# Attention on one core: expansions and output lifted out of PSUM by ScalarE, low parts and gating on GpSimd, mask pass of 64 rows

### What is the reference?

```python
qe = einsum('hbtd,hde->hbte', q, Wq_exp)     # six expansions of each query, ke likewise
qe = qe * mask[..., None]                    # a token's unused experts are zero
attn = softmax(einsum('rbqhd,rbkhd->rbhqk', qe, ke) / D ** 0.5, axis=-1)
o = einsum('rbhqk,rbkhd->rbqhd', attn, ve)
o = einsum('rbthd,rbth->bthd', o, rw)        # mixed by the routing weights
o = o * silu(g)                              # gate
```

### What does the change do?

ScalarE copies each expansion a second time, from PSUM to SBUF (whole), and copies the output from PSUM to SBUF (raw_o). GpSimd makes Y from whole and X, and gates raw_o; VectorE does neither any more. GpSimd gets a second place per tile, which opens when the mixture that precedes the tile's first maxima is done; the gate, one mask product and one Y go there. The expansion of SHARED comes before that of AB. The mask pass reads 64 rows of each half, zeros beyond the four filled ones, and the Y product is the last of the three, with its wait.

```diff
+        whole = [m.sb(f"whole{n}", [P, T]) for n in two]
+        raw_o = m.sb("raw_o", [P, T])
...
-        EXPANDED = (1, 2)
+        EXPANDED = (2, 1)
...
-                for half in two:
-                    ch.link(nc.gpsimd.memset(sel[p][half * DH:half * DH + NSEL, :].bitcast(F32), 0.0))
+                for x in (sel[p], veil[p]):
+                    ch.link(nc.gpsimd.memset(x[:, :].bitcast(F32), 0.0))
...
+            def beside_first_maxima(u, t, first):
+
+                if not first:
+                    pool.wait_ge(mixed_ready, u * TT + t - 1)
+
+            def rest(p, u, n):
+
+                pool.wait_ge(qh_ready, u * 2 + EXPANDED[n])
+                pool.wait_ge(whole_ready, u * 2 + EXPANDED[n])
+                nc.gpsimd.tensor_tensor(Y[p][:, n, :], whole[n][:, :], X[p][:, n, :].bitcast(F32), ALU.subtract
+                                        ).then_inc(ql_ready, 1)
+
+            def gate(i, p, u):
+                pool.wait_ge(o_lifted, u + 1)
+                pool.wait_ge(vg_full[p], (i + 1) * 32)
+                pool.wait_ge(o_free[p], i * 16 + 16)
+                nc.gpsimd.tensor_tensor(o[p][:, :], raw_o[:, :], sg[p][:, :], ALU.mult).then_inc(o_ready, 1)
...
 
             def step(i, p, u, first):
                 if left(u) >= 1:
+                    beside_first_maxima(u, 0, first and p == 0)
+                    choose(i + p, 1 - p, u + 1, 1)
                     beside_maxima(u, 0)
                     choose(i + p, 1 - p, u + 1, 2)
                 masked_sums(u, 0)
+                if not first:
+                    beside_first_maxima(u, 1, False)
+                    gate(i - 1, p, u - 2)
                 if left(u) >= 1:
                     beside_maxima(u, 1)
                     low_keys(i + p, 1 - p, u + 1)
                 masked_sums(u, 1)
-                for j in two:
-                    if left(u) >= 2:
-                        beside_maxima(u, 2 + j)
-                        choose(i + 1, p, u + 2, j)
-                    masked_sums(u, 2 + j)
+                if left(u) >= 2:
+                    beside_maxima(u, 2)
+                    choose(i + 1, p, u + 2, 0)
+                masked_sums(u, 2)
+                if left(u) >= 1:
+                    beside_first_maxima(u, 3, False)
+                    rest(1 - p, u + 1, SHARED)
+                    beside_maxima(u, 3)
+                    rest(1 - p, u + 1, AB)
+                masked_sums(u, 3)
 
             for j in range(3):
                 choose(0, 0, 0, j)
             low_keys(0, 0, 0)
-            for j in two:
-                choose(0, 1, 1, j)
+            rest(0, 0, SHARED)
+            rest(0, 0, AB)
+            choose(0, 1, 1, 0)
             every_unit(pool, step)
+            for p in two:
+                gate(U // 2 - 1, p, U - 2 + p)
...
                     if t == 0:
-                        pe.wait_ge(ql_ready, u * 2 + EXPANDED[n])
-                    terms = [(X, KK), (Y, KK), (X, KL)]
-                    if n == AB:
-                        for j in two:
-                            rows = slice(j * DH, j * DH + NSEL)
-                            if not (first and t == 0):
-                                pe.wait_ge(probs_ready, (u * TT + t) * 4 - 3 + j)
-                            nc.tensor.matmul(ps_score[n][:, j, :], sel[p][rows, cols], veil[p][rows, :], start=True, stop=False)
+                        pe.wait_ge(qh_ready, u * 2 + EXPANDED[n])
+                    terms = [(X, KK), (X, KL), (Y, KK)] if n == SHARED else [(sel, veil), (X, KK), (X, KL), (Y, KK)]
                     for r, (x, y) in enumerate(terms):
+                        if t == 0 and x is Y:
+                            pe.wait_ge(ql_ready, u * 2 + EXPANDED[n])
                         for j, half in enumerate(halves):
-                            if n == SHARED and r == 0 and not (first and t == 0):
-                                pe.wait_ge(probs_ready, (u * TT + t) * 4 - 1 + j)
-                            last = nc.tensor.matmul(ps_score[n][:, j, :], x[p][half, n, cols], y[p][half, :],
-                                                    start=(n == SHARED and r == 0), stop=(r == 2))
+                            if r == 0 and not (first and t == 0):
+                                pe.wait_ge(probs_ready, (u * TT + t) * 4 - 3 + 2 * n + j)
+                            weights = x[p][half, cols] if x is sel else x[p][half, n, cols]
+                            last = nc.tensor.matmul(ps_score[n][:, j, :], weights, y[p][half, :], start=(r == 0),
+                                                    stop=(r == len(terms) - 1))
                     last.then_inc(qk_done, 1)
...
-                    for j in two:
-                        expand_ab(i + p, 1 - p, u + 1, j)
+                    expand_ab(i + p, 1 - p, u + 1, 0)
+                    expand_shared(1 - p, u + 1)
                 scores(i, p, u, 1, first)
                 if not first:
                     turn(bu, 3, False)
                 if left(u) >= 1:
+                    expand_ab(i + p, 1 - p, u + 1, 1)
                     expand_ab(i + p, 1 - p, u + 1, 2)
-                    expand_shared(1 - p, u + 1)
...
+                if not first_unit(u):
+                    act.wait_ge(ql_ready, u * 2 - 2 + EXPANDED[n])
                 act.wait_ge(exp_done, u * 2 + EXPANDED[n])
                 nc.scalar.copy(X[p][:, n, :], ps_exp[n][:, :]).then_inc(qh_ready, 1)
+                nc.scalar.copy(whole[n][:, :], ps_exp[n][:, :]).then_inc(whole_ready, 1)
+
+            def lift(u, first):
+
+                act.wait_ge(pv_done, u + 1)
+                if not first:
+                    act.wait_ge(o_ready, u)
+                nc.scalar.copy(raw_o[:, :], ps_o[:, :]).then_inc(o_lifted, 1)
...
+                if not first_pair:
+                    lift(u - 2, isinstance(u, int) and u == 2)
                 weigh_first(u, 0)
                 softmax(u, 1, first)
                 if not first:
                     take_turned(u - 1, 3, 1 - p, False)
                 if left(u) >= 1:
-                    take(1 - p, u + 1, AB, first)
+                    take(1 - p, u + 1, SHARED, first)
                 weigh_first(u, 1)
                 softmax(u, 2, first)
                 take_turned(u, 0, p, first_pair)
                 if left(u) >= 1:
-                    take(1 - p, u + 1, SHARED, first)
+                    take(1 - p, u + 1, AB, first)
...
-            def rest(p, u, n):
-
-                dve.wait_ge(qh_ready, u * 2 + EXPANDED[n])
-                V.tensor_tensor(Y[p][:, n, :], ps_exp[n][:, :], X[p][:, n, :].bitcast(F32), ALU.subtract).then_inc(ql_ready, 1)
...
-            def gate(i, p, u):
-                dve.wait_ge(pv_done, u + 1)
-                dve.wait_ge(vg_full[p], (i + 1) * 32)
-                dve.wait_ge(o_free[p], i * 16 + 16)
-                V.tensor_tensor(o[p][:, :], ps_o[:, :], sg[p][:, :], ALU.mult).then_inc(o_ready, 1)
-
             def step(i, p, u, first):
-                first_pair, first = first, first and p == 0
-
-                def between(t):
-                    if t == 0 and not first_pair:
-                        gate(i - 1, p, u - 2)
-                    if t == 2 and left(u) >= 1:
-                        rest(1 - p, u + 1, AB)
-                    if t == 3 and left(u) >= 1:
-                        rest(1 - p, u + 1, SHARED)
```

More of the change, by code:

```diff
@@ L691, in attention @@
             "exp_done", "qh_ready", "ql_ready", "qk_done", "nmax_ready", "probs_ready", "ez_ready"))
+        whole_ready, o_lifted = m.sem("whole_ready"), m.sem("o_lifted")
         tz_ready, z_ready, inv_ready, cf_ready, first_ready, raw_ready, mix = (m.sem(n) for n in (
@@ L862, in expand_shared @@
                 if not first_unit(u):
-                    pe.wait_ge(ql_ready, u * 2)
+                    pe.wait_ge(qh_ready, u * 2 - 1)
+                    pe.wait_ge(whole_ready, u * 2 - 1)
                 nc.tensor.matmul(ps_exp[SHARED][:, :], Wx[p][:, 0, :], q[p][:, :], start=True, stop=True).then_inc(exp_done, 1)
@@ L870, in expand_ab @@
                     if not first_unit(u):
-                        pe.wait_ge(ql_ready, u * 2 - 1)
+                        pe.wait_ge(qh_ready, u * 2)
+                        pe.wait_ge(whole_ready, u * 2)
                 pe.wait_ge(masked_ready, u * 3 + j + 1)
@@ L913, in values @@
                     if not first:
-                        pe.wait_ge(o_ready, u)
+                        pe.wait_ge(o_lifted, u)
                 for c in (2 * part, 2 * part + 1):
@@ L942, in step @@
                     values(bi, bp, bu, first_unit(bu), 1)
-            for j in range(3):
+            expand_ab(0, 0, 0, 0)
+            expand_shared(0, 0)
+            for j in (1, 2):
                 expand_ab(0, 0, 0, j)
-            expand_shared(0, 0)
             every_unit(pe, step)
@@ L1019, in _ @@
             keys(0, 0, 0, True)
-            for n in two:
+            for n in (SHARED, AB):
                 take(0, 0, n, True)
```

(29 more changed lines are left out.)

### What did one profiled run look like?

One profiled execution on the slowest core, in us unless ns is written; L12 is line 12 of the kernel. 1 busy time (PEld: TensorE's weight loads), 2 busy tenths in 40 slices (PEclk: granted clock), 3 DMA queues, 4 the chain that ended last, 5 costly groups with the idle time before them and its releaser, 6 DMA issues. The chain is left out here.

```text
span 2884.7 us, 33937 instructions
## 1 busy us (share of the span) xinstructions
PE 2476.0 (86%) x10156; PEld 1654.2 (57%) x10156; DVE 1790.2 (62%) x2651; ACT 1231.6 (43%) x2450; POOL 1002.5 (35%) x1004
## 2 busy tenths in 40 slices
PE   7999949999999995981999997469898866699889
PEld 5788724444444443861888885335444315588767
DVE  4320239999999995651655553669988986311133
ACT  3222038888888884221555553643222113211121
POOL 0102034444444432535000001348988984110010
PEclk9999969999999997975999998689999998899979
DMA  5263344334433324846677773734444535200021
GB/s 183 77 182 116 97 104 113 106 103 111 115 103 108 109 74 117 307 156 229 232 229 230 233 230 122 235 117 162 173 151 150 177 126 182 66 22 22 11 99 66
DMA packets 269652, 399.91 MB, mean 139 GB/s; under 512 B 33392, under 2 KB 116352, under 8 KB 269536
## 3 DMA queue, kind: packets, MB, share of 16 engines
q1 hardware_dynamic: 234848, 347.64, 38.2%
q10 hardware_dynamic: 28704, 33.08, 3.4%
q0 software_dynamic: 5984, 17.73, 1.8%
HBM read 304.09 MB, written 94.31 MB: 138 GB/s over the span
## 5 line engine op out<-in xcount | busy, mean ns | idle before, releaser
L977 ACT ACTIVATE attn_probs<-attn_ps_score,attn_nmax 128x512 f32<-128x512 f32 x512 | 342.6, 673 | 18.0 <-DVE attn_nmax L1052 18.0
L2456 PE MATMUL scan_ps_o<-scan_qs,scan_sel 128*128 128x512 f32 x512 | 266.3, 639 | 82.6 <-DVE scan_qs L2400 81.0
L2418 DVE TENSOR_TENSOR_SCAN scan_st<-scan_ps_dec,scan_kv 128x512 f32<-128x512 f32 x256 | 305.9, 1209 | 10.0 <-POOL scan_kv L2370 9.9
L2456 PEld LDWEIGHTS scan_ps_o<-scan_qs,scan_sel 128*128 128x128 f32 x512 | 89.6, 195 | 230.8 <-DVE scan_qs L2400 151.0
L1066 DVE SCALAR_TENSOR_TENSOR attn_mixed<-attn_probs,attn_cf,attn_mixed 128x512 f32<-128x512 f32 x256 | 192.6, 752 | 9.0
L818 POOL TENSOR_TENSOR attn_masked<-attn_spread,attn_q 128x512 f32<-128x512 f32 x96 | 121.7, 1269 | 181.5 <-DVE attn_nmax L1052 163.8
L1041 DVE TENSOR_REDUCE attn_raw<-attn_ps_score 128x2 f32<-128x1024 f32 x128 | 156.0, 1219 | 28.8 <-PE attn_ps_score L896 28.3
L896 PE MATMUL attn_ps_score<-attn_KK,attn_X 64*128 64x512 f32 x512 | 171.4, 475 | 0.0
L2370 POOL TENSOR_TENSOR scan_kv<-scan_vb,gla_gk 128x512 f32<-128x512 f32 x128 | 160.6, 1275 | 12.3 <-DMA scan_vb<-gv 5.4
L891 PE MATMUL attn_ps_score<-attn_veil,attn_sel 4*128 4x512 f32 x256 | 125.2, 501 | 44.6 <-ACT attn_probs L977 19.0
L2370 POOL TENSOR_TENSOR scan_kv<-scan_vb,scan_gk 128x512 f32<-128x512 f32 x128 | 158.9, 1271 | 2.4 <-DVE scan_st L2418 2.4
(11 more groups left out here) (435 smaller groups left out, 6654.1 us busy)
## 6 DMA issues: line engine op xcount, KB each, us to landing
scan_vb<-gv SPq DMA_DIRECT2D x256, 256.0 KB
moe_raw<-in_L_ffn_gating SPq DMA_DIRECT2D x92, 512.0 KB
attn_spread<-rows SPq DMA_DIRECT2D x64, 384.0 KB
moe_raw<-in_L_ffn_linear SPq DMA_DIRECT2D x46, 512.0 KB, 5.4
rows_x<-out_zeros SPq DMA_DIRECT2D x23, 512.0 KB, 8.2
moe_xb<-rows_x SPq DMA_DIRECT2D x23, 512.0 KB, 6.3
rows_y<-moe_y ACTq DMA_DIRECT2D x23, 512.0 KB, 6.4
sg<-proj_tile SPq DMA_DIRECT2D x32, 256.0 KB, 2.0
```

Of the source, the lines that this page charges most:

```text
L977: nc.scalar.activation(probs[b][:, at_j, :], ps_score[n][:, j, :], ACT.Exp, bias=nmax[b][:, at_j:at_j + 1], accum_out=Z[b][:, at_j:at_j + ...
L2418: V.tensor_tensor_scan(st[r][:, :], ps_dec[n % 2][:, :], kv[r][:, :], 0.0, ALU.mult, ALU.add).then_inc(st_ready, 1)
L2456: nc.tensor.matmul(ps_o[w][:, :], sel[:, P - GPH - GPH * d:2 * P - GPH - GPH * d], qs[i % RING][:, :], start=(d == 0), stop=(d == HALF - 1 ...
```

### How long did it take before?

| What | Value |
|---|---|
| Time, median | 2886.59 us |
| Profiled execution: its own time, and its span | 2886.44 us, 2884.7 us |
| Busy over the span: TensorE, VectorE, ScalarE, GpSimd | 2476.0, 1790.2, 1231.6, 1002.5 us |
| Stretch 404 to 1106 us (attention): TensorE, VectorE, ScalarE, GpSimd busy | 672.60, 674.10, 565.04, 307.30 us |
| Granted TensorE clock in that stretch | 0.99 |
| Exponential L977 (ScalarE), 512 of them | mean 673 ns |
| Maxima L1041 (VectorE), AB and SHARED, 128 of each | mean 1219 and 1223 ns |
| Mixture step L1066 (VectorE), 256 of its second form | mean 752 ns |
| Mask product L818 (GpSimd), 96 | mean 1269 ns |
| Masked sum L829 (GpSimd), 128 | mean 516 ns |

### Did it help?

The edit hardly moved the run time (-0.41%).

The changed kernel takes 2876.38 us (median of six runs, 2873.41 to 2882.28); the kernel before takes 2889.23 us in the runs beside it. The ratio is 0.9959, with a 95% interval from 0.9941 to 0.9976: faster by about 12 us, where 40 were forecast, and above the range of 2832 to 2872 us.

The account below looks back on a forecast made before the run. VectorE was taken to set the pace of three attention tiles in four, another loop once freed. Gains of 36 + 13 less 5 and 4 gave 40 us, so 2847 us, range 2832 to 2872 us.

Parts of the forecast that it names:

- The three tiles that give a piece away fall from 5.61 to 5.23 us, 36 us in all: Attention tiles 0, 2 and 3 of 32 units: without VectorE's moved piece another loop ends last, gaining about 36 us.
- 64 rows in the mask pass shorten the loop by 0.1 us a tile, 13 us: Second mask pass on TensorE: first product starts sooner, perhaps 0.1 us gained in each of 128 tiles, 13 us.
- GpSimd's pieces of 1.27 us nearly fit beside maxima of 1.22 us: GpSimd's second place per tile: its pieces nearly fit beside VectorE's maxima; no cost for it in the sum.
- If GpSimd overruns, the masked sums come late and the reciprocal waits: Strongest way to slower: GpSimd overruns into VectorE's mixture, 0.6 us in each of 96 tiles, 58 us, 2905 us.
- ScalarE becomes a second limit, 5 us: ScalarE's extra copy in three tiles of four leaves some 5.0 us of work per tile; 5 us taken back.
- First Y and last gate cost 4 us once: The first Y and last gate run serially on the slower engine, costing some 4 us once.

### Why the forecast had the right side and the wrong size

The forecast was a gain of 40 us; about 12 came. The main cause of the missing 28 us is that GpSimd's gate waits for ScalarE's late copy of the output in tile 1 and so pushes the low part of the keys into VectorE's mixture, which is stretched from 2.28 to 3.44 us. Tile 1 took 6.21 us, where tile 0 took 5.06: 30 x (6.21 - 5.06) = about 34 us in the 30 of 32 units whose tile 1 shows it. That is more than the missing 28 us, because other steps of the forecast brought more than they were given. With the copy alone made earlier the kernel took 2841.2 us, and with the gate alone moved to the next tile 2848.7 us, against 2876.38 us for the change as it was made.

- *The three tiles that give a piece away fall from 5.61 to 5.23 us, 36 us in all.* Near enough: they fell to 5.06, 5.11 and 5.33 us (5.18 without four units of a low clock, below), mask pass included. With the mask pass put back to 4 rows tiles 0 and 2 took 5.28 and 5.25 us, so that the moved piece alone is worth some 0.3 us in these two.
- *64 rows in the mask pass shorten the loop by 0.1 us a tile, 13 us.* Right in kind, somewhat small. With 4 rows put back alone the kernel took 2896.85 us, about 18 us more than with 64, some 6 us of it from more tiles at a low clock; tiles 0 and 2 became 0.21 and 0.14 us longer. Behind the second mask pass of 4 rows the first product starts 0.43 us later; behind one of 64 rows it starts 0.01 us later. The Trainium skill, "TensorEngine Tiling (Array Packing)", section "Tiling Modes", says that changing the tiling mode drains TensorE. The trace, which labels the passes 4*128 and 64*128, agrees with such a drain, at about 0.4 us here; no run shows the drain itself.
- *GpSimd's pieces of 1.27 us nearly fit beside maxima of 1.22 us.* This is the step that failed: the sum put the gate's wait and the overrun at nothing, and they cost about 34 us. The lengths were right (1.27 to 1.32 us), and two such pieces do fit in one tile when both start on time: with the copy made earlier tile 1 took 5.10 us. What was not followed is when the gate's input is there: ScalarE's copy stood last in a row of three pieces, ended at 910.09 us, and the place had opened at 908.31. The sum asked only whether ScalarE could absorb the copy, not who waits for it.
- *If GpSimd overruns, the masked sums come late and the reciprocal waits.* This was the forecast's way to a slower kernel. The overrun came, by far the most of it in tile 1, and its price was looked for in the wrong place. The reciprocal's waits stayed at 0.3 us in the whole run; the mixture steps themselves became longer while GpSimd worked beside them.
- *ScalarE becomes a second limit, 5 us.* Not seen as a limit: with the gate alone moved and ScalarE's program unchanged, tiles 0 and 1 took 5.06 and 5.05 us. A small cost came in another way in tile 3: Y of AB waits 0.35 us for its copy, and the first mixture step beside it takes 0.92 us instead of 0.74.
- *First Y and last gate cost 4 us once.* The first maxima came no later (402.70 against 403.02 us), since the mask rows arrive last there (TensorE waits 17.47 us for their DMA). From the last first maxima to the end of the last gate it took 1111.21 - 1091.33 = 19.9 us against 1118.19 - 1101.21 = 17.0 us: 2.9 us more.
- *Not foreseen:* TensorE's granted clock fell in tile 3 of four units (0.60 and then 0.50 over 3.7 us of the one read); those tiles took some 1.05 us more each, 4 us together. Tile 0 of unit 1 took 7.57 us at a clock of 0.58, against 5.15 us at 0.87 before.

Why a mixture step and not a maximum suffers: the mixture reads both its inputs from SBUF, the maxima read PSUM. Beside a gate of 1.30 us the maxima kept their 1.22 us. The Trainium skill, "SBUF — State Buffer", section "SBUF: two separate sides", says that VectorE and GpSimd share a port pair under an exclusive lock, and that a VectorE instruction with two SBUF inputs contends there with a GpSimd instruction that reads SBUF. The trace agrees that both are slowed: the mixture grew by 1.16 us, and GpSimd's own piece from 1.27 to 1.74 us. No run here shows the lock itself.

### What carries over to other kernels?

When work is moved to an engine that must work in gaps of another, check two times for each piece: how long it lasts, and when its last input is ready against when the gap opens. A piece that fits by length and starts late does what a piece that is too long does: here it pushed the next piece out of its gap. No wait of the freed engine named the collision in this kernel; there it showed as longer instructions, a mean of 858 ns instead of 752 for the same mixture step, and on GpSimd as the 1.82 us that the gate waited for its copy.

### What was not expected of the hardware?

- A GpSimd piece of 1.27 us that falls into the mixture, behind the last 0.44 us of another, costs VectorE 1.16 us and itself takes 1.74 us. At the end of the stage a single gate fell into the last mixture: it took 1.43 us, and the two mixture steps beside it 2.42 us instead of 1.54.
- From the start of the second mask pass to the start of the first product, which has 64 rows, it is 0.43 us when the mask pass has 4 rows and 0.01 us when it has 64.
- TensorE's granted clock went from 1.00 to 0.50, that is from 2.4 to 1.2 GHz, behind a tile in which TensorE was busy 4.32 of 5.20 us. It did so in four of the units 2 to 29; another unit's tile 2 with 4.31 of 5.19 us busy was followed by 1.00. With the copy made earlier TensorE was busy 125.52 of the 130 us from 520 to 650 us (120.06 in the changed kernel), and the clock stayed at 1.00 there. What decides between the units was not tried and stays open.
